# A recommendation tower on one core: twelve tables looked up by one-hot matmuls, and the stage order rewritten

**Profiler page.** The page is one execution under the profiler, slowest core; times in us unless marked ns, Lnnn a source line. Parts: engine busy times, 40 slices in busy tenths (PEclk is TensorE's granted clock), DMA queues, the critical chain, the costliest instruction groups (busy, mean ns, idle before and its releaser), DMA issues.

```text
span 116.7 us, 3352 instructions
## 1 busy us (share of the span) xinstructions
PE 92.2 (79%) x1450; PEld 77.1 (66%) x1450; DVE 52.1 (45%) x111; ACT 66.1 (57%) x96; POOL 76.0 (65%) x82
## 2 busy tenths in 40 slices
PE   0049999999999589897537795999789995639992
PEld 0027786686687367676427675998679994629992
DVE  3079938977977939933260120025201330105301
ACT  5089599999999997619643340265006851402040
POOL 6777868777777777877777777777677674000000
PEclk9999999999999999999995997699958999996898
DMA  1899259998687711011121121121122122000000
GB/s 42 216 360 382 76 92 321 354 352 279 247 240 184 270 48 45 22 44 52 45 67 51 45 67 55 46 67 51 51 58 60 45 59 59 6 0 6 0 0 1
DMA packets 7454, 13.02 MB, mean 112 GB/s; under 512 B 2736, under 2 KB 4528, under 8 KB 7440
## 3 DMA queue, kind: packets, MB, share of 16 engines
q1 hardware_dynamic: 5200, 8.22, 21.5%
q0 software_dynamic: 2240, 4.59, 13.7%
HBM read 12.81 MB, written 0.00 MB: 110 GB/s over the span
## 4 chain that ended last, share of the span: by engine, by line
POOL 63%; issue 20%; PE 10%; DMA 2%; POOLq 1%; DVE 1%
POOL got L217 62%; PE hid L474 2%; PE gram L446 2%; PE tail L484 2%; DMA got<-in_tbl,idx 2%; PE hid L484 2%; POOLq L96 1%; PE tail L492 1%; PE emb L460 1%; POOL upper L211 0%; DVE et L345 0%; DVE h2t L340 0%; PE emb L434 0%; POOL upper L207 0%; POOL ident L209 0%
## 5 line engine op out<-in xcount | busy, mean ns | idle before, releaser
L217 POOL DMA_INDIRECT got<-in_tbl,idx x70 | 74.0, 1058 | 21.2 <-issue 21.2
L417 PE MATMUL emb<-hot,hi 128*128 128x512 f32 (+1 forms) x84 | 27.2, 434 | 8.3 <-ACT hi L228 7.0
L334 DVE TENSOR_SCALAR hot<-sids,rowid 128x512 fp32r<-128x512 int16 (+1 forms) x68 | 26.8, 461 | 4.1 <-DMA sids<-in_small_ids 3.8
L417 PEld LDWEIGHTS emb<-hot,hi 128*128 128x128 f32 x84 | 16.6, 209 | 15.3 <-issue 7.0
L238 ACT ACTIVATE et<-emb 128x512 f32<-128x512 f32 (+1 forms) x17 | 19.2, 1193 | 9.8 <-PE emb L434 9.7
L423 PE MATMUL emb<-hot,lo 128*128 128x512 f32 (+1 forms) x84 | 23.2, 399 | 0.0
L446 PE MATMUL gram<-et 128*26 128x26 f32 x1024 | 12.8, 193 | 7.6 <-issue 5.8
L423 PEld LDWEIGHTS emb<-hot,lo 128*128 128x128 f32 x84 | 16.6, 205 | 3.1
L328 DVE TENSOR_TENSOR lo<-raw,hi 128x1024 fp32r<-128x1024 f32 (+2 forms) x11 | 12.9, 1176 | 11.3 <-ACT hi L228 11.3
L446 PEld LDWEIGHTS gram<-et 128*26 128x26 f32 x1024 | 10.7, 105 | 10.3 <-issue 7.5
L434 PE MATMUL emb<-ident,got 128*128 128x128 f32 x70 | 11.6, 293 | 6.5 <-DMA got<-in_tbl,idx 5.0
(11 more groups left out here) (27 smaller groups left out, 39.1 us busy)
## 6 DMA issues: line engine op xcount, KB each, us to landing
raw<-in_small SPq DMA_DIRECT2D x7, 512.0 KB, 6.8
sids<-in_small_ids SPq DMA_DIRECT2D x10, 128.0 KB, 4.7
raw<-in_small SPq DMA_DIRECT2D x2, 640.0 KB, 6.1
got<-in_tbl,idx POOLq DMA_INDIRECT x70, 3.3
w1s<-in_w SPq DMA_DIRECT2D x1, 768.0 KB, 7.8
raw<-in_small SPq DMA_DIRECT2D x2, 256.0 KB, 4.8
w2s<-in_w SPq DMA_DIRECT2D x1, 512.0 KB, 8.8
idx<-in_ids SPq DMA_DIRECT2D x1, 54.0 KB, 1.8
```

What stands on the lines that cost most here:

```text
L217: pool.indirect_dma_start(got[:, c, q - FULL, :], None, tables[ORDER[q]][:, :], bass.IndirectOffsetOnAxis(idx[:, c, ORDER[q]:ORDER[q] + 1], 0)
L334: nc.vector.tensor_scalar(hot[:, n % HOTS, 0:WIDTH[t]], sids[:, t % RAWS, COLS[t]], rowid[:, KINDS.index(CHUNKS[t]), ch:ch + 1], None, ALU ...
L417: nc.tensor.matmul(bank[:, 0:WIDTH[t]], hi[:, t % SPLITS, ch * D:(ch + 1) * D], hot[:, (DONE[t] - CHUNKS[t] + ch) % HOTS, 0:WIDTH[t]], sta ...
```

**Timings so far.**

- time, median of 3 runs: 118.99 us
- profiled execution: time, span: 118.46 us, 116.7 us
- busy: TensorE, VectorE, ScalarE, GpSimd: 92.2, 52.1, 66.1, 76.0 us
- 70 indirect gathers (L217): 74.0 us busy
- lookup matmuls hi, lo (L417, L423), 84 each: 27.2, 23.2 us busy
- one-hots on VectorE (L334), 68: 26.8 us busy
- chain that ended last: GpSimd 63%, issue 20%, TensorE 10%

**Reference program.**

```python
e = jnp.stack([tbl_0[ids[:, 0]], ..., tbl_26[ids[:, 26]]], axis=1)   # 512 samples x 27 tables x 128
z = all 351 dot products e[b, i] . e[b, j], i < j
h = jnp.concatenate([z, dense_ctx], axis=1)                          # 351 + 16 columns
h = jnp.maximum(h @ W_top1 + b_top1, 0.0)                            # 512 wide
h = jnp.maximum(h @ W_top2 + b_top2, 0.0)                            # 256 wide
y = h @ W_top3                                                       # 512 x 1
```

**Modification.** Twelve tables are looked up for all samples: the eight of 1,000 rows and four of 1,250. That makes 104 chunks of 512 columns, where there were 74 of 512 and 10 of 256, and 15 gathers in each block, 60 in all. ScalarE makes one one-hot per table, not two. `hot_used`, one count per chunk, becomes `runs_used`, one count per run of up to four chunks, and there are 16 one-hot buffers for 14. The gathered slots come first in `et`, and a group copy walks it with samples outermost. All transposes of blocks 0 and 1 stand between lookups, and the dot products and layers have a new order.

```diff
-SMALL = [f for f in range(NF) if ROWS[f] == 1000] + [f for f in range(NF) if ROWS[f] == 1250][:2]
+NS = 12
+SMALL = ([f for f in range(NF) if ROWS[f] == 1000] + [f for f in range(NF) if ROWS[f] == 1250])[:NS]
...
-ORDER = SMALL + BIG
...
+ORDER = BIG + SMALL
...
-BYACT = [2] * (FULL - 1) + [0, 0]
+BYACT = [1] * NS
...
-LOWAT = [1] * FULL + [CHUNKS[FULL] - 1]
-RAWS, SPLITS, HOTS, EBANKS = 4, 3, 14, 3
+LOWAT = 1
+RAWS, SPLITS, HOTS, EBANKS = 4, 3, 16, 3
...
-GROUPS_BEFORE = {FULL - 3: [0], FULL - 2: [1, 2], FULL - 1: list(ALL_GROUPS[3:])}
...
+BEFORE = {2: (0, 0), 3: (0, 1), 5: (0, 2), 6: (0, 3), 8: (1, 0), 9: (1, 1), 10: (1, 2), 11: (1, 3)}
...
-DVE_COPIES = [(c, ALL_GROUPS[-1]) for c in range(1, BLOCKS)]
+DVE_COPIES = [(2, NG - 1), (3, NG - 1)]
...
-            return (et[:, c * P:(c + 1) * P, slots[0]:slots[-1] + 1].rearrange("p b q -> p q b"),
-                    emb[USE[c, g] % EBANKS][:, 0:len(slots) * P].rearrange("p (q b) -> p q b", b=P))
+            return (et[:, c * P:(c + 1) * P, slots[0]:slots[-1] + 1],
+                    emb[USE[c, g] % EBANKS][:, 0:len(slots) * P].rearrange("p (q b) -> p b q", b=P))
...
-                                             start=False, stop=(ch == CHUNKS[t] - 1)).then_inc(hot_used, 1)
...
+                                                    start=False, stop=(ch == CHUNKS[t] - 1))
+                        last.then_inc(runs_used, 1)
```

More of the change, by code:

```diff
@@ L28 @@
 TP = P
-SMALL = [f for f in range(NF) if ROWS[f] == 1000] + [f for f in range(NF) if ROWS[f] == 1250][:2]
+NS = 12
+SMALL = ([f for f in range(NF) if ROWS[f] == 1000] + [f for f in range(NF) if ROWS[f] == 1250])[:NS]
 BIG = [f for f in range(NF) if f not in SMALL]
-ORDER = SMALL + BIG
[L32 to L36, removed]
+ORDER = BIG + SMALL
+NB = len(BIG)
 CHUNKS = [-(-ROWS[f] // TP) for f in SMALL]
@@ L43 @@
 RUN = 4
+RUNS = [[(r, min(r + RUN, b)) for a, b in PIECES[t] for r in range(a, b, RUN)] for t in range(NS)]
+RUNS_DONE = [sum(len(runs) for runs in RUNS[:t + 1]) for t in range(NS)]
+RUN_OF = [n for n, run in enumerate(run for t in range(NS) for run in RUNS[t]) for _ in range(*run)]
 KINDS = sorted(set(CHUNKS))
 DONE = [sum(CHUNKS[:t + 1]) for t in range(NS)]
-BYACT = [2] * (FULL - 1) + [0, 0]
+BYACT = [1] * NS
 ACT_HOTS = [sum(BYACT[:t]) for t in range(NS)]
 DVE_HOTS = [sum(CHUNKS[:t]) - ACT_HOTS[t] for t in range(NS)]
-LOWAT = [1] * FULL + [CHUNKS[FULL] - 1]
-RAWS, SPLITS, HOTS, EBANKS = 4, 3, 14, 3
+LOWAT = 1
+RAWS, SPLITS, HOTS, EBANKS = 4, 3, 16, 3
 GROUP = 4
[L53 to L57, removed]
-GROUPS_BEFORE = {FULL - 3: [0], FULL - 2: [1, 2], FULL - 1: list(ALL_GROUPS[3:])}
[L63 to L66, removed]
-DVE_COPIES = [(c, ALL_GROUPS[-1]) for c in range(1, BLOCKS)]
+GROUPS = [list(range(q, min(q + GROUP, NB))) for q in range(0, NB, GROUP)]
+NG = len(GROUPS)
+BEFORE = {2: (0, 0), 3: (0, 1), 5: (0, 2), 6: (0, 3), 8: (1, 0), 9: (1, 1), 10: (1, 2), 11: (1, 3)}
+EMB_USES = ([use for t in range(NS) for use in ([BEFORE[t]] if t in BEFORE else []) + [t]]
+            + [(2, 0), "z0", (2, 1), "z1", (2, 2), (2, 3), (3, 0), "z2", (3, 1), (3, 2), (3, 3), "z3"])
+DVE_COPIES = [(2, NG - 1), (3, NG - 1)]
 USE = {what: n for n, what in enumerate(EMB_USES)}
-BLOCK_USES = [max(USE[c, NG - 1], USE[FULL - 1]) + 1 for c in range(BLOCKS)]
+BLOCK_USES = [max(USE[c, NG - 1], USE[NS - 1]) + 1 for c in range(BLOCKS)]
 ND = NF - 1
@@ L116, in build @@
         upper = sb("upper", [P, FOLDS, NF])
-        got = sb("got", [P, BLOCKS, NF - FULL, D])
+        got = sb("got", [P, BLOCKS, NB, D])
         et = sb("et", [P, BATCH, NF])
@@ L138, in group_views @@
         def group_views(c, g):
-            slots = GROUPS[c][g]
-            return (et[:, c * P:(c + 1) * P, slots[0]:slots[-1] + 1].rearrange("p b q -> p q b"),
-                    emb[USE[c, g] % EBANKS][:, 0:len(slots) * P].rearrange("p (q b) -> p q b", b=P))
+            slots = GROUPS[g]
+            return (et[:, c * P:(c + 1) * P, slots[0]:slots[-1] + 1],
+                    emb[USE[c, g] % EBANKS][:, 0:len(slots) * P].rearrange("p (q b) -> p b q", b=P))
         def uses_copied(engine, uses):
@@ L163, in build @@
         hi_made, lo_made = sem("hi_made"), sem("lo_made")
-        hot_made, act_hot_made, hot_used = sem("hot_made"), sem("act_hot_made"), sem("hot_used")
+        hot_made, act_hot_made, runs_used = sem("hot_made"), sem("act_hot_made"), sem("runs_used")
         squared, warmed = sem("squared"), sem("warmed")
         emb_full, emb_copied, emb_copied_dve = sem("emb_full"), sem("emb_copied"), sem("emb_copied_dve")
-        gathered = [[sem(f"gathered{c}_{g}") for g in ALL_GROUPS] for c in range(BLOCKS)]
+        gathered = [[sem(f"gathered{c}_{g}") for g in range(NG)] for c in range(BLOCKS)]
         gram_full, dots_made = sem("gram_full"), sem("dots_made")
@@ L180, in _ @@
                 if t >= RAWS:
-                    sp.wait_ge(hot_used, DONE[t - RAWS])
+                    sp.wait_ge(runs_used, RUNS_DONE[t - RAWS])
                 sp.dma_start(sids[:, t % RAWS, :], small_ids[t, :].partition_broadcast(TP)).then_inc(sids_in[t], 16)
@@ L214, in _ @@
             for c in range(BLOCKS):
-                for g, slots in enumerate(GROUPS[c]):
+                for g, slots in enumerate(GROUPS):
                     for q in slots:
-                        pool.indirect_dma_start(got[:, c, q - FULL, :], None, tables[ORDER[q]][:, :],
+                        pool.indirect_dma_start(got[:, c, q, :], None, tables[ORDER[q]][:, :],
                                                 bass.IndirectOffsetOnAxis(idx[:, c, ORDER[q]:ORDER[q] + 1], 0)
@@ L224, in split_high @@
                 if t >= SPLITS:
-                    act.wait_ge(hot_used, DONE[t - SPLITS])
+                    act.wait_ge(runs_used, RUNS_DONE[t - SPLITS])
                 for n, (a, b) in enumerate(PIECES[t]):
@@ L231, in copy_small, with copy_group @@
             def copy_small(t):
[L232 to L238, removed]
+                act.wait_ge(runs_used, RUNS_DONE[t])
+                nc.scalar.activation(et[:, :, NB + t], emb[USE[t] % EBANKS][:, :], ACT.Copy).then_inc(emb_copied, 1)
+            def copy_group(c, g):
+                act.wait_ge(emb_full, c * NG + g + 1)
+                nc.scalar.activation(*group_views(c, g), ACT.Copy).then_inc(emb_copied, 1)
             def one_hots(t):
@@ L255, in one_hots @@
                     if n >= HOTS:
-                        act.wait_ge(hot_used, n - HOTS + 1)
+                        act.wait_ge(runs_used, RUN_OF[n - HOTS] + 1)
                     nc.scalar.activation(hot[:, n % HOTS, :], square[:, m % 2, :], ACT.Relu,
@@ L280, in _ @@
             one_hots(0)
-            for t in range(FULL):
-                if t + 1 < FULL:
+            for t in range(NS):
+                if t + 1 < NS:
                     split_high(t + 1)
                     one_hots(t + 1)
-                copy_groups(0, GROUPS_BEFORE.get(t, []))
+                if t in BEFORE:
+                    copy_group(*BEFORE[t])
                 copy_small(t)
-            split_high(FULL)
             act.wait_ge(vec_in, 48)
-            copy_groups(1, ALL_GROUPS[:-1])
-            copy_groups(2, [0])
+            copy_group(2, 0)
             fold_first(0)
-            copy_small(FULL)
-            copy_groups(2, [1])
+            fold_first(1)
             relu_1(0, 0)
-            copy_groups(2, [2])
+            copy_group(2, 1)
             relu_1(0, 1)
-            fold_first(1)
-            copy_groups(2, [3])
             relu_2(0)
+            copy_group(2, 2)
             relu_1(1, 0)
-            copy_groups(3, [0])
+            relu_1(1, 1)
             fold_first(2)
-            relu_1(1, 1)
-            copy_groups(3, [1])
             relu_2(1)
-            copy_groups(3, [2])
+            copy_group(3, 0)
             relu_1(2, 0)
-            copy_groups(3, [3])
+            copy_group(3, 1)
             relu_1(2, 1)
+            copy_group(3, 2)
             fold_first(3)
@@ L325, in _ @@
                     for n, (a, b) in enumerate(PIECES[t]):
-                        if ch == a + LOWAT[t]:
+                        if ch == a + LOWAT:
                             dve.wait_ge(hi_made, PIECE0[t] + n + 1)
@@ L332, in _ @@
                     if n >= HOTS:
-                        dve.wait_ge(hot_used, n - HOTS + 1)
-                    nc.vector.tensor_scalar(hot[:, n % HOTS, 0:WIDTH[t]], sids[:, t % RAWS, COLS[t]],
+                        dve.wait_ge(runs_used, RUN_OF[n - HOTS] + 1)
+                    nc.vector.tensor_scalar(hot[:, n % HOTS, :], sids[:, t % RAWS, :],
                                             rowid[:, KINDS.index(CHUNKS[t]), ch:ch + 1], None,
@@ L344, in copy_last_group @@
                 dve.wait_ge(emb_full, (c + 1) * NG)
-                nc.vector.tensor_copy(*group_views(c, ALL_GROUPS[-1])).then_inc(emb_copied_dve, 1)
+                nc.vector.tensor_copy(*group_views(c, NG - 1)).then_inc(emb_copied_dve, 1)
             def copy_y(c):
```

(68 more changed lines are left out.)

**Predicted.** The limit was to move from the gathers to lookups followed by TensorE's rest: 63 + 1.3 + 33 + 17.2 = 114.5 us of span, plus 1.8 gives 116.3 us. Predicted 116.5 us, range 111.5 to 121.5.

**After the run.** Change in run time: +9.5%.

The kernel takes 131.21 us after the change, the median of 4 runs (129.26 to 132.35), where the kernel before took 118.79 us on the same chip. The ratio is 1.095, with a 95% interval of 1.0804 to 1.1096: slower by 11 to 12 us. Executions of one kernel scatter by some per cent here with the granted clock; medians and ranges are of all of them, ratios and intervals of the less disturbed ones, and the profiled execution of the kernel after, at 132.35 us, is the longest of its four.

What follows compares the result with a forecast made beforehand.

Steps and rivals of the forecast that it cites:

- lookups to 63 us: Lookup stage: VectorE alone busy from about 6 to 60 us; with waits at table borders, lookups end at 63 us.
- a last copy of 1.3 us: Between the end of the lookups and TensorE's remaining work: the last copy, put at 1.3 us.
- TensorE's rest of 33 us: TensorE's work behind the lookups, before the tail: about 47 us before, forecast at 33 us after subtractions.
- a tail of 17.2 us: End of the kernel, after the last gather landed before: 17.2 us, forecast to stay the same.
- 1.8 us between span and time: Whole kernel: time was put 1.8 us above span, 114.5 us of span giving 116.3 us.
- the half table: Taken off TensorE's 47 us: half-table lookup work, put at nearly the whole stretch from 60 to 66 us.
- transposes: Taken off TensorE's 47 us behind the lookups: about 3 us of transposes.
- waits for gathers: Taken off TensorE's 47 us behind the lookups: about 5 us of waiting for gathers.
- ScalarE was called the limit: Lookup stage before the change: ScalarE limits, being busy 6.00 of 6.00 us at 30 to 36 us.
- as busy as summed: VectorE in the lookups after the change: 37.9 us for 92 one-hots plus 15.8 us of subtractions.
- The gathers: GpSimd: ten gathers fewer, starts 1.36 us apart, last landing near 86 us, span floor about 103 us, gain 13 us.
- The rival: VectorE and ScalarE wait for each other, lookups end at 68 us, undivided dot products leave gaps: 121 us; slower 0.32.

**Why the prediction was wrong.**

The forecast was 116.5 us, faster, on the sum of lookups to 63 us, a last copy of 1.3 us, TensorE's rest of 33 us, a tail of 17.2 us, and 1.8 us between span and time. The profiled execution had 65.6, 1.4, 46.1 and 16.7 us, and 2.6 us between span and time.

**The main cause.** The change's new order of TensorE's work behind the lookups makes it slower. With the dot products of blocks 1 and 2 put back between layers and transposes, and block 2's transposes forward, the kernel with the twelve tables took 119.87 us, not 131.21, and went from 9.5% to 2.1% slower than the kernel before. So 8 to 10 of the 11 to 12 us lost are the order. In the two profiled executions, what lies behind the lookups went from 62.90 to 54.60 us: TensorE was busy 2.6 us less there (the same matmuls at a higher clock), and without work 5.7 us less. The 2.1% that stay (interval 0.6 to 3.7%) belong to the rest of the change, twelve tables above all; how they arise is not shown.

**The step that failed** is the 33 us between the first dot product and the tail. It was what the old order took, 47 us, less the half table, less transposes, less waits for gathers. From the first dot product to the last group's transposes the profiled execution took 113.09 - 66.95 = 46.1 us, as long as the same stretch before (99.51 - 53.26 = 46.2 us). The forecast took the old durations for a new order, and so put two things at nothing. First, dot products in one piece run out of instructions. A stretch of TensorE's timeline after the change:

```profile
95.11 1.25 PE L432 MATMUL gram<-et 128*26 128x26 f32 x127
98.37 1.25 PE L432 MATMUL gram<-et 128*26 128x26 f32 x128 [2.02 <-issue]
101.82 0.20 PE L432 MATMUL gram<-et 128*26 128x26 f32 x1 [2.20 <-issue]
```

A batch of 128 is done in 1.25 us, and then TensorE stands for 2 us or more. With half the dot products left out, the time fell by 19.5 us where their own work is 5 us; with each done as two halves of the same columns, it rose by 32 us. The instruction packets went from 11 to 7 and to 19. In the trace after the change, packets began at 96.08 and 99.53 us and took 1.11 and 0.96 us, and the dot products went on 1.2 and 1.3 us after they had ended. A layer's 24 matmuls take 3 us, so layers between the quarters give the next packet time: the gaps ahead of dot products fell from 10.6 to 8.0 us, though not to nothing. The Trainium skill, in Runtime: NRT & Kernel Launch, section Instruction fetch mechanics, states that each engine fetches its instructions itself in blocks of 16 KiB, 256 instructions, and that this is mostly hidden. The packets agree with the block (0.18 MB in 11, and 128 matmuls with their loads each); that it is hidden doesn't hold here, by gaps of up to 2.28 us.

Second, the granted clock fell behind such gaps, though not behind each: in 101.80 to 111.90 us, behind gaps of 2.02 and 2.20 us, it was 0.53, and 12 matmuls of a layer took 2.90 us there, 1.57 us at the full clock; behind the gap of 2.28 us at 116.02 us it stayed full. With half the dot products left out, and 2.3 us of gaps, the mean clock was 0.984, not 0.908. That the gaps alone bring it down is not shown. Also z is waited for where no layer stands behind the dot products: 2.46 us ahead of block 0's first layer. Both parts of the order count: dividing the dot products of both blocks, with block 2 left late, gave 127.3 us; bringing block 2's transposes and dot products forward undivided gave 125.96 us; both together 119.87 us. Dividing one block alone left the median within 0.4 us of the changed kernel's, with a scatter that could hide 2 to 3 us.

**Even the best order was under-estimated.** With dot products and layers interleaved, as in the kernel of 119.87 us, the same stretch took 102.02 - 63.98 = 38.0 us, 5 us above the 33. So, in these two executions, 8.1 of the 13.1 us by which the term was too small are the new order, and 5.0 the subtractions. The half table was put at nearly the whole stretch from 60 to 66 us, but in the timeline before it ran from 62.65 to 66.16 us, 3.5 us:

```profile
61.88 1.12 PE L434 MATMUL emb<-ident,got 128*128 128x128 f32 x4 [2.48 <-DMA got<-in_tbl,idx]
62.65 1.20 PE L417 MATMUL emb<-hot,hi 128*128 128x256 f32 x4
...
65.76 0.40 PE L423 MATMUL emb<-hot,lo 128*128 128x256 f32 x2
```

Most of the rest of those 6 us was a wait for gathers, which the 5 us of waits then took off a second time. Nor was anything put in the place of those waits: issue gaps in this stretch were 5.2 us, where they were 3.9 us before.

**The lookups were about right.** I put their end at 63 us. It was 62.6 us with the interleaved order and 65.6 us in the profiled execution, where TensorE waited until 58.8 us for block 1's last gather, and the last table was looked up at a granted clock of 0.72. The reasons given were only half right. ScalarE was called the limit before by a row, 30 to 36 us, in which TensorE was busy 6.00 of 6.00 us too. After the change VectorE was as busy as summed (53.6 us), but TensorE was busy throughout as well, and with 3.2 us of one-hots moved from VectorE to ScalarE the first dot product started at 66.25 us, where it had started at 66.95 us after the change and at 63.98 us in the interleaved order, so nothing was gained that shows. Whether TensorE or ScalarE held them in that run stays open.

**The gathers were wrong, with little effect.** I had 60 gathers land by 86 us at 1.36 us apart. They took 74.3 us on GpSimd, as 70 had taken 74.0, started 1.55 us apart, and the last started at 94.3 us. TensorE's order, behind by then, hid that one. Block 1's last gather was not hidden: it started at 55.3 us, where the forecast's pace gives 42.4, and TensorE waited 1.98 us for it before the last table.

**The tail was right.** From the last group's transposes at 113.09 us to the end of the span it took 16.7 us, where 17.2 us were forecast from the last landing.

**The rival was named too small.** I did name gaps from undivided dot products, together with lookups to 68 us, at 121 us. It lacked the count (128 dot products take 1.25 us to run and over 3 us to be supplied) and the clock.

**The small parts** did nothing that can be measured: with the old walk of the group copies the changed kernel took 129.81 us, and the kernel before took 119.07 us with the new walk and 118.55 us with one count per run, all three within the scatter of the kernel they were made from.

**What to carry to other kernels.**

A duration is a property of the order it was measured in: when a change rewrites the order of the engine that will set the end, price that order from its own neighbours, and don't subtract parts from the old total. Long stretches of very short matmuls should stand between long ones; look for idle time called issue that returns after a fixed count of instructions, and for a lower granted clock behind it. Moving work from a slow queue to a busy engine pays only as far as that engine has time left: here TensorE was busy 4.7 us longer even in the better order (96.9 us, 92.2 before), and the ten gathers saved gave GpSimd no time back (74.3 us for 60, 74.0 for 70).

**What the runs showed of the hardware.**

- TensorE got its instructions in packets of 0.18 MB / 11 = 16 KB, and 128 matmuls with their weight loads used one up. In undivided dot products a new batch of 128 started every 3.3 to 3.7 us, though it ran in 1.25 to 1.7 us.
- The gathers on GpSimd were longer beside VectorE's lookup work. After the change, the 30 that ran beside neither a one-hot nor a subtraction took 0.94 us at the median and 1.10 at most, 9 beside one-hots alone 1.28 us, and 21 beside a subtraction 1.68 us. In the kernel before these medians were 0.94, 1.28 and 1.07 us. The timeline after shows one beside a subtraction:

```profile
10.90 1.21 DVE L315 TENSOR_TENSOR lo<-raw,hi 128x1024 fp32r<-128x1024 f32 x1
11.01 2.01 POOL L209 DMA_INDIRECT got<-in_tbl,idx  x1 [0.30 <-issue]
```

  It took 2.01 us, 1.07 us more than the shortest, and the subtraction had 1.10 us left when it began. The Trainium skill, in GPSIMD Engine Reference, section Specifications, states that GpSimd shares its SBUF interfaces with VectorE, with contention when a VectorE instruction has two SBUF inputs, as this subtraction has. The row agrees, but gathers beside one-hots alone were longer too, and no run here took the subtractions away, so it is not shown to be the cause.
- The walk of a strided copy matters on ScalarE: 128x512 elements from PSUM took 1217 ns with single elements scattered in SBUF, and 668 ns with four neighbours written at a time. It held both ways: 679 ns in the kernel before with the new walk, 1195 ns in the kernel after with the old.
